# First attention on whole parts of the array, two batches' queries made in the loop, and DVE's copy of the values' result in the first eight groups

**Profiler page.** One profiled execution on the slowest core, in us unless ns is written; L12 is line 12 of the kernel. 1 busy time (PEld: TensorE's weight loads), 2 busy tenths in 40 slices (PEclk: granted clock), 3 DMA queues, 4 the chain that ended last, 5 costly groups with the idle time before them and its releaser, 6 DMA issues.

```text
span 445.4 us, 6298 instructions
## 1 busy us (share of the span) xinstructions
PE 358.9 (81%) x1976; PEld 239.1 (54%) x1977; DVE 234.0 (53%) x721; ACT 162.9 (37%) x258; POOL 148.5 (33%) x174
## 2 busy tenths in 40 slices
PE   3899899988889666699999697414999999999930
PEld 2443333334335343254668686412788888888830
DVE  5784333145214657636325979587355554545516
ACT  4564343432445413232112464120244444444414
POOL 5289600001001210501103312335466666666420
PEclk9996555556558989759999789555799999999985
DMA  6200000000000000700000453100111111112126
GB/s 212 68 2 2 1 4 1 3 0 1 3 1 1 1 0 6 208 1 0 1 1 19 123 151 110 47 2 12 29 49 49 41 47 47 47 41 47 32 65 242
DMA packets 17015, 19.14 MB, mean 43 GB/s; under 512 B 2280, under 2 KB 11968, under 8 KB 16992
## 3 DMA queue, kind: packets, MB, share of 16 engines
q1 hardware_dynamic: 14496, 13.73, 9.8%
q0 software_dynamic: 2496, 5.12, 4.3%
HBM read 14.05 MB, written 4.65 MB: 42 GB/s over the span
## 4 chain that ended last, share of the span: by engine, by line
PE 68%; DVE 21%; DMA 3%; issue 3%; ACT 3%; POOL 1%; SPq 1%; DVEq 0%; POOLq 0%; ACTq 0%
PE ps L1050 55%; PE ps L1490 4%; DVE xn L487 3%; PE ps L1143 3%; DVE stats L475 2%; DVE mx L532 2%; DMA dnT<-y_dram 2%; DVE uplo L707 1%; PE ps L1150 1%; DVE on L544 1%; PE ps L1055 1%; PE ps L1465 1%; DVE x L716 1%; PE ps L1366 1%; DMA x<-in_x_dram 1%
## 5 line engine op out<-in xcount | busy, mean ns | idle before, releaser
L338 POOL TENSOR_SCALAR rstd<-mv 128x4 f32<-128x4 f32 x16 | 4.1, 257 | 193.6 <-DVE mv L478 193.6
L440 POOL DMA_INDIRECT y_dram<-yb,dst_row x39 | 38.4, 984 | 33.4 <-DVE yb L849 33.4
L434 POOL DMA_INDIRECT xg<-xn_dram,src_row x39 | 37.9, 972 | 16.9 <-PE ps L1465 9.4
L939 ACT ACTIVATE ex<-ps 77x1024 f32<-77x1024 f32 x32 | 30.9, 1014 | 33.1 <-PE ps L1050 33.1
L1050 PE MATMUL ps<-dnT,hhT 128*128 x312 | 41.4, 275 | 0.6 <-DVE yb L849 0.6
L1018 ACT ACTIVATE gl<-ps 128x512 f32<-128x512 f32 x39 | 23.3, 597 | 47.4 <-PE ps L1050 47.4
L1050 PEld LDWEIGHTS ps<-dnT,hhT 128*128 128x128 f32 x312 | 37.8, 191 | 4.1 <-issue 0.8
L532 DVE TENSOR_REDUCE mx<-ps 128x4 f32<-128x308 f32 x64 | 28.1, 473 | 21.7 <-PE ps L1050 21.1
L1050 PE MATMUL ps<-uphi,xghi 128*128 x78 | 35.3, 452 | 0.8 <-DVE xghi L835 0.6
L1024 ACT ACTIVATE hhT<-ps 128x512 f32<-128x512 f32 x39 | 23.3, 598 | 31.3 <-PE ps L1490 31.3
L1050 PE MATMUL ps<-kb,qh 128*128 128x308 f32 x64 | 28.2, 506 | 7.1 <-DVE mx L532 6.9
(11 more groups left out here) (207 smaller groups left out, 683.5 us busy)
## 6 DMA issues: line engine op xcount, KB each, us to landing
upn<-in_L_ffn_gate_up_w_dram SPq DMA_DIRECT2D x8, 512.0 KB, 4.3
dnn<-in_L_ffn_down_w_dram SPq DMA_DIRECT2D x8, 256.0 KB, 4.6
dnT<-y_dram SPq DMA_DIRECT2D x4, 512.0 KB, 6.1
xn_dram<-xn SPq DMA_DIRECT2D x4, 256.0 KB, 2.4
out_dram<-x SPq DMA_DIRECT2D x4, 256.0 KB, 2.3
x<-in_x_dram SPq DMA_DIRECT2D x3, 256.0 KB, 3.9
xg<-xn_dram,src_row POOLq DMA_INDIRECT x39, 2.6
y_dram<-yb,dst_row POOLq DMA_INDIRECT x39, 2.3
```

Source lines behind the costliest of these rows:

```text
L434: g.indirect_dma_start(xg[:, k % XR, :], None, xn_dram, bass.IndirectOffsetOnAxis(ap=src_row[:, k:k + 1], axis=0)).then_inc(gathered[k % X ...
L440: g.indirect_dma_start(y_dram, bass.IndirectOffsetOnAxis(ap=dst_row[:, k:k + 1], axis=0), yb[:, k % 2, :], None).then_inc(scattered[k % 2] ...
L939: s.activation(ex[:, p % RING, :, :], ps[0:KEYS, 2 * h:2 * h + 2, :], ACT.Exp, scale=SCALE).then_inc(act_ex, 1)
```

**Starting point.**

| | us |
|---|---|
| three runs: median, lowest, highest | 447.83, 444.09, 448.19 |
| the profiled execution | 447.54 |
| its span in the profile | 445.4 |
| PE, DVE, ACT, POOL busy in the span | 358.9, 234.0, 162.9, 148.5 |
| mean granted clock | 0.803 |

**Reference program.**

```
v, k, q = (feature_map(x) for x in (ctx, ctx, layernorm(x)))    # z = x_h @ fm_w.T + fm_b; [exp(z), exp(-z)]
scores  = einsum('nqhd,nkhd->nhqk', q, k) / sqrt(128)           # 16 heads, 16 features, 512 queries, 77 keys
attn    = softmax(scores)
x       = x + einsum('nhql,nlhd->nqhd', attn, v).reshape(...) @ fc_w.T + fc_b
x       = x + moe0(layernorm(x))      # 8 experts, top 2, and a shared one
x       = x + masked_attention(layernorm(x), ctx)
x       = x + moe1(layernorm(x))      # 8 experts, top 2, tokens gathered into blocks
```

**Modification.**

- Scores use all 32 rows of a part and 128 columns of keys (the 51 beyond the 77 are another batch's keys or zeros), so banks 0 to 3 are written on 128 partitions. The unused rows of the features get the bias `UNUSED`, whose exponential is 0. `Vx` and `ex` get 128 partitions, the ones beyond 77 being cleared once: `Vx`, the tail of `kst` and half of `ex` by POOL, the other half by DVE. Exponentials still read and write 77 partitions.
- The front makes the queries of batches 0 and 1 alone. Those of batches 2 and 3 are made in the loop at g = 3 of batches 0 and 1 (steps 3 and 7), ahead of that step's scores, after the transposes of x at g = 2; the keys' transposes for batches 1, 2 and 3 are at steps 3, 7 and 11. Query exponentials are of 1024 columns in place of 512, but for batch 0. Normalising x of batches 2 and 3 is in the loop at g = 1, statistics of batch 3 at step 0.
- Batch 0's maxima are turned, copied and sent by group (`turn_max0`, `copy_mT0`, one DMA each), the last in step 0 with the last two products. The first scores wait for the first group's DMA.
- The rounding of queries moves from DVE to POOL, and `kb` of batch 0 is made by group.
- DVE copies the values' result out of PSUM for steps 0 to 7, ACT for the others.
- The fills change: there were 34 (16 among the maxima, 4 at transposes, 14 ahead of the loop), now there are 18, 14 of them before and around the first products and four among the maxima.

```diff
+UNUSED = -1.0e4
...
+OT_DVE = 8
...
-        kst = sb("kst", [P, NG, NB * KEYS], at=l0)
+        kst = sb("kst", [P, NG, NB * KEYS + P - KEYS], at=l0)
...
-        Vx = sb("Vx", [KEYS, NB, NG * P], at=l0)
-        ex = sb("ex", [KEYS, RING, 2, SEQ], at=l0)
+        Vx = sb("Vx", [P, NB, NG * P], at=l0)
+        ex = sb("ex", [P, RING, 2, SEQ], at=l0)
...
-            for b in range(NB):
-                sp.wait_ge(act_mT, b + 1)
+            for g in range(NG):
+                sp.wait_ge(act_mT, g + 1)
+                sp.dma_start(qs[FD:P:R, 0, g, :], mT0[:, g, :]).then_inc(shifted[0][g], 16)
+            for b in range(1, NB):
+                sp.wait_ge(act_mT, NG + b)
...
+            g.memset(Vx[:, :, :], 0.0)
+            g.memset(kst[:, :, NB * KEYS:], 0.0).then_inc(pool_zero, 1)
...
+            def round_queries(b, q):
+                if b >= 2:
+                    g.wait_ge(pe_max, HEADS * (b - 1))
+                g.wait_ge(act_qs, NG * b + q + 1)
+                g.tensor_copy(qh[:, b % 2, q, :], qs[:, b, q, :]).then_inc(pool_qh, 1)
...
-            spread_keys(0)
+            for q in range(NG):
+                spread_keys(0, q, q + 1)
+                round_queries(0, q)
             layernorm_rstd(0, 2)
+            spread_keys(1, 0, NG)
+            for q in range(NG):
+                round_queries(1, q)
+            g.memset(ex[:, RING // 2:, :, :], 0.0).then_inc(pool_zero, 1)
             layernorm_rstd(0, 3)
-            g.wait_ge(dve_xn, NB * NI)
-            for b in range(1, NB):
-                spread_keys(b)
+            spread_keys(2, 0, NG)
+            for q in range(NG):
+                round_queries(2, q)
+            spread_keys(3, 0, NG)
             add_bias(0)
             ordered(g.iota(iota8[:, :, :], pattern=[[0, NT], [-1, E0]], base=E0, channel_multiplier=0,
                            allow_small_or_imprecise_dtypes=True))
+            for q in range(NG):
+                round_queries(3, q)
...
+            def copy_oT(G):
+                v.wait_ge(pe_av, G + 1)
+                if G >= 2:
+                    v.wait_ge(pe_T, G - 1)
+                v.tensor_copy(oT[:, G % 2, :], bank[6]).then_inc(dve_oT, 1)
...
+            v.memset(ex[P // 2:P, 0:RING // 2, :, :], 0.0).then_inc(dve_zero, 1)
...
-            round_queries(0)
-            for n in range(0, 6):
+            for n in range(HEADS):
                 max_of(0, n)
-            layernorm_apply(0, 2)
-            for n in range(6, 11):
-                max_of(0, n)
-            layernorm_apply(0, 3)
-            for n in range(11, HEADS):
-                max_of(0, n)
-            round_queries(1)
...
+                if 1 <= G <= OT_DVE:
+                    copy_oT(G - 1)
...
-                if g == NI - 1 and b + 2 < NB:
-                    round_queries(b + 2)
+                if G == 0:
+                    v.wait_ge(ld_x[NB - 1], 16)
+                    layernorm_stats(NB - 1)
+                if g == 1 and b + 2 < NB:
+                    layernorm_apply(0, b + 2)
...
-            for b in range(NB):
-                copy_xT(0, b, bank[0 if b == 0 else 6])
-                copy_vx(b)
-                if b == NB - 1:
-                    copy_mT(0)
-                queries(b)
+            for g in range(NG - 1):
+                keys(g)
+            copy_xT(0, 0, bank[0])
+            keys(NG - 1)
+            for g in range(NG):
+                queries(0, g, 1)
+            copy_xT(0, 1, bank[6])
+            copy_mT0(0)
+            queries(1, 0, 2)
+            copy_mT0(1)
+            queries(1, 2, 2)
+            s.wait_ge(pool_zero, 1)
+            copy_vx(0)
+            copy_mT0(2)
+            s.wait_ge(dve_zero, 1)
...
                 b, g = divmod(G, NG)
+                turned = g == NG - 1 and b + 2 < NB
+                if turned:
+                    queries(b + 2, 0, 2)
+                    queries(b + 2, 2, 2)
+                    copy_vx(b + 1)
...
-                        s.activation(ex[:, p % RING, :, :], ps[0:KEYS, 2 * h:2 * h + 2, :], ACT.Exp, scale=SCALE).then_inc(act_ex, 1)
-                if G >= 1:
+                        s.activation(ex[0:KEYS, p % RING, :, :], ps[0:KEYS, 2 * h:2 * h + 2, :], ACT.Exp, scale=SCALE).then_inc(act_ex, 1)
+                if G == 0:
+                    copy_mT0(NG - 1)
+                if G > OT_DVE:
                     copy_oT(G - 1)
                 if g == 2 and b + 1 < NB:
                     copy_mT(b + 1)
+                if g == 2 and b + 2 < NB:
+                    copy_xT(0, b + 2, bank[5])
+                if g == 3 and b == NB - 2:
+                    copy_vx(NB - 1)
...
+                if b == 0 and i == 0:
+                    pe.wait_ge(pool_kb, g + 1)
+                elif n == 0:
+                    pe.wait_ge(pool_kb, NG + b)
+                if n == 0 and b >= 2:
...
                 if i == 0:
-                    pe.wait_ge(dve_qh, NG * b + g + 1)
...
+            def turn_max0(g):
+                pe.wait_ge(dve_max, NI * (g + 1))
+                if g >= 1:
+                    pe.wait_ge(act_mT, g)
+                for i in range(NI):
+                    ins = pe.transpose(bank[7][0:GH, i * P:(i + 1) * P], mx[:, 0, i, GH * g:GH * g + GH], ident[:, :])
+                ins.then_inc(pe_nmT, 1)
...
                 b, g = divmod(G, NG)
                 pe.wait_ge(shifted[b % 2][g], 16 * (b // 2 + 1))
-                if G >= 1:
+                if G == 0:
+                    pe.wait_ge(act_qs, NG * 2)
+                elif g == NG - 1 and b + 2 < NB:
+                    pe.wait_ge(act_qs, NG * (b + 3))
+                else:
                     pe.wait_ge(act_ex, 2 * G)
-                else:
-                    pe.wait_ge(act_qs, NG * NB)
                 for j in range(GH):
-                    rows = slice(R * j, R * j + FD + 1)
-                    ins = mm(bank[j][0:KEYS, :], kst[rows, g, b * KEYS:(b + 1) * KEYS], qs[rows, b, g, :])
+                    rows = slice(R * j, R * j + R)
+                    ins = mm(bank[j], kst[rows, g, b * KEYS:b * KEYS + P], qs[rows, b, g, :])
                     if j % 2:
                         ins.then_inc(pe_sc, 1)
...
+            def wait_oT(G):
+                if G < OT_DVE:
+                    pe.wait_ge(dve_oT, G + 1)
+                else:
+                    pe.wait_ge(act_oT, G - OT_DVE + 1)
...
             pe.wait_ge(pool_ident, 1)
+            fill(7)
+            pe.wait_ge(ld_l0, 16)
+            pe.wait_ge(ld_ctx, 16)
+            spread(ctxT, slice(0, NB * KEYS), NB * KEYS, 3).then_inc(pe_kz, 1)
+            fill(2)
+            transpose_xn(0, 0, bank[0])
+            fill(2)
+            pe.wait_ge(act_kst, 1)
+            queries(0)
+            fill(3)
             pe.wait_ge(act_kst, NG)
-            transpose_xn(0, 0, bank[0])
-            turn_keys(0)
-            queries(0)
-            pe.wait_ge(act_vx, 1)
             transpose_xn(0, 1, bank[6])
             for n in range(0, 6):
-                fill(1)
+                if n < 4:
+                    fill(1)
                 max_job(0, n)
-            turn_keys(1)
...
             queries(1)
-            for n in range(6, 11):
-                fill(1)
+            max_job(0, 7)
+            turn_keys(0)
+            for n in range(8, 10):
                 max_job(0, n)
-            pe.wait_ge(act_vx, 2)
-            transpose_xn(0, 2, bank[6])
-            fill(2)
-            turn_keys(2)
-            queries(2)
-            for n in range(11, HEADS):
-                fill(1)
+            turn_max0(1)
+            for n in range(10, 14):
                 max_job(0, n)
-            turn_max(0)
-            pe.wait_ge(act_vx, 3)
-            transpose_xn(0, 3, bank[6])
-            fill(2)
-            turn_keys(3)
-            queries(3)
-            fill(14)
+            turn_max0(2)
...
+                turned = g == NG - 1 and b + 2 < NB
+                if turned:
+                    queries(b + 2)
+                elif G < STEPS:
                     scores(G)
+                if G == 0:
+                    for n in range(14, HEADS):
+                        max_job(0, n)
+                    turn_max0(NG - 1)
                 if b + 1 < NB:
                     for n in range(MAX_SPLIT[g][0], MAX_SPLIT[g][1]):
                         max_job(b + 1, n)
@@ -1226,11 +1301,18 @@
                     values(G - 1)
                 if G >= 2:
                     turn_values(G - 2)
+                if turned:
+                    turn_keys(b + 1)
+                    scores(G)
                 if b + 1 < NB:
                     for n in range(MAX_SPLIT[g][1], MAX_SPLIT[g][2]):
                         max_job(b + 1, n)
                     if g == 2:
                         turn_max(b + 1)
+                        if b + 2 < NB:
+                            transpose_xn(0, b + 2, bank[5])
+                    if g == 3 and b + 2 == NB:
+                        turn_keys(NB - 1)
...
```

(58 more changed lines are left out.)

50 lines of the change are left out of this document (26 added, 24 removed).

**Forecast.** PE at the 1.2 GHz level was taken to bound the loop. Loop start 13.5 us earlier, at 21.2, plus a 98.8 us loop put last values at 120.0 for 151.70: 447.5 - 31.7 = 415.8, so 416 us, range 403 to 436.

**Effect.** The kernel now needs 4.3% less time.

| | before | after |
|---|---|---|
| runs: median (lowest to highest), us | 447.16 (444.09 to 448.19) | 428.21 (426.20 to 432.68) |
| the profiled execution, us | 447.54 | 432.68 |
| its span | 445.4 | 430.5 |
| first scores of the loop | 34.76 | 21.57 |
| last values of the loop | 151.70 | 129.02 |

The kernel is faster: ratio 0.9572, 95% interval 0.9503 to 0.9641, 19 us. Forecast were 416 us and a range of 403 to 436.

A forecast was written before the change was run, and what follows sets the result against it.

The forecast's parts named there:

- the main case: Whole kernel: loop at the upper clock nearly throughout, 416 us, own range 406 to 427, chance 0.55.
- the rival of an alternating clock: Loop: the clock falls in steps with few products and returns, half the loop low, 434 us, chance 0.17.
- The bound and the clock: First attention's loop: PE bounds it at 1.2 GHz; covering whole parts of the array lifts the clock.
- The front: Before the loop: shorter chain puts first scores at 21.2 us for 34.76, 13.5 us earlier.
- The loop at full clock: Loop by batch: 24.9, 25.4, 24.4, 3 for POOL and 21.1, summing to 98.8 us.
- The loop runs at the upper level nearly throughout: Loop: padded scores and values cover all of the array, so full clock from the loop's start in most slices.
- Behind it nothing is changed: After the loop's last values: same work, so the 31.7 us saved by then stay saved.
- POOL's late tables: Group 9: rounding of batch 3 delays POOL's rstd to 84.5, DVE asks near 80.5; 3 us added (0 to 6).
- DVE's copy: Loop, groups 0 to 7: values' copy on DVE, 0.69 us; no gain, 0.7 in steps awaiting the last maximum.

The follow-up runs named there:

- a1_oldparts: Changed kernel with scores again on 17 rows by 77 columns and values on 77 rows: 447.84, 449.86, 438.6 and 451.43 us.
- b1_partsonly: Kernel before with whole parts of the array alone, its front, queries and ACT copies kept: 416.17 us, ratio 0.9286.
- b4_loopfill: Changed kernel with fills in the loop's first two steps and five behind the scores of steps 3 and 7: 426.13 us, ratio 0.9537.
- b2_both: Changed kernel with POOL's tables ahead of rounding batch 3's queries and ACT copying in all steps: 425.79 us, ratio 0.9549.
- b3_latefill: b2_both with three fill matmuls before each of four transposes of batch 3's x in the first mixture of experts: 422.48 us, ratio 0.9461.
- a2_otact: Changed kernel with ACT copying the values' result out of PSUM in all 16 steps: 425.67 us, ratio 0.9498.
- c4_parts_dve: Kernel before with whole parts, and DVE in place of ACT copying the values' result in steps 0 to 7: 420.70 us, ratio 0.9437.
- c1_parts_late: Kernel before with whole parts, plus four fills before each of four transposes of batch 3's x in the first mixture of experts: 411.08 us, ratio 0.9220.
- a0_after: The changed kernel itself, run once more without edits: 428.94 us, ratio 0.9553.
- a3_pool: Changed kernel with POOL's tables and mask work ahead of the rounding of batch 3's queries: 418.91 us, ratio 0.9316.
- c3_values: Kernel before with whole parts for the values alone, scores again 17 rows by 77 columns: 434.72 and 425.98 us.
- c2_scores: Kernel before with whole parts for the scores alone, values again on 77 rows: 415.79 and 425.98 us.

**Why the prediction was right, and where its sum failed.**

The direction, the mechanism and the range held. The 416 us did not: the time is 12 us above it, outside the main case's own range by 1, and inside the range only because that reached to the rival of an alternating clock. Step by step:

- **The bound and the clock** were right. Whole parts lift the clock, shown from both sides: taken out of the changed kernel, its time rises by 10 to 22 us, with 99 us of the loop at 0.50 (a1_oldparts); put alone into the old one, they give 30 us (b1_partsonly). PE was 88% busy in 99 us at 0.50, and 73% busy in 36 us at 1.00. The Trainium skill (TensorE: Matmul & The Clock Gate, Part 1, The HAM clock gate) has the gate follow how busy TensorE is; by busy time alone the trace does not agree, since these 88% were at the lower level and these 73% at the upper one.
- **The front** was sized right, 21.57 for a forecast of 21.2, by two errors that cancel. The first reduce came at 13.91 and not 12.3, since DVE's normalisation ran at 0.61 us apiece beside POOL's rounding, for 0.28; the work among the maxima cost less than the 2 us. POOL's rounding is 0.62 us, within the bounds of 0.51 and 0.96. The reduce didn't wait for it: the first product stands behind the transposes of batch 1's x, which wait for DVE.
- **The loop at full clock** was forecast at 98.8; b4_loopfill measured 98.84 at 0.97. By batch it is 25.15, 25.37, 27.30 and 21.02 us for 24.9, 25.4, 24.4 + 3 and 21.1. The sums by batch held; that the total agrees to 0.04 is luck, since this kernel has fills of its own and was at half clock for 7 us. Full-size scores take 1.14 us, 0.04 more than before, where the forecast put nothing.
- **"The loop runs at the upper level nearly throughout"** failed: in the profile of after 34 us of it were at half clock, and the loop was 107.45, 8.6 more than forecast. In steps 0 to 7 it cost 59.97 us for the 50.52 of b4_loopfill. I had counted what the loop's steady steps cover, and not its first two, which have no values yet and wait for DVE's maxima; but whether the clock falls there differs between executions of the same code (b2_both, b3_latefill), so that account isn't shown. The median run is 4.5 us shorter than the profiled one; if all of that lies in the loop, the miss there is about 4 in the median, an estimate.
- **"Behind it nothing is changed"** was true of the code and wrong of the time: 301.5 us for 293.7, with PE busy 237.91 for 230.12. This miss of 7.8 us is as large as the loop's. It is the same work at another clock, below.
- **POOL's late tables**: DVE waited 1.15 us where 3 was added. The whole price is larger than the wait: a maximum then waited 2.18 us and the clock fell, for 3.6 us in after and 6 to 7 in a2_otact and b4_loopfill. Steps 8 to 11 took 26.46 to 27.36 us with it and 23.69 without (b1_partsonly, b2_both), so 2.8 to 3.7 us: right in place and size, by a path with a fall of the clock in it that the sum didn't name. (The time of POOL's rstd adds up to 84.8, not 84.5, which changes nothing.)
- **DVE's copy**: forecast without gain, and with 0.7 us in the chain of some steps. It costs nothing: step 4 takes 5.61 us with it and 5.58 without (c4_parts_dve, b1_partsonly). The forecast of 5.6 for this step had the 0.7 in it, so its other terms were 0.7 short; that they cancel is luck.

The balance of the two profiled executions: 31.7 forecast, less 0.4 for the front, 8.6 for the loop and 7.8 behind it, is 14.9, which is 447.54 - 432.68. With 4 instead of 8.6 for the loop it is 19.5; the medians differ by 19.

**The half of the forecast that hid a loss.** I set the 13.5 us that the front gives against nothing, because the loop's added work was inside my 24.9 and 25.4. Set against whole parts alone it shows. Front: 36.73 - 21.41 = 15.3 us shorter with the moved queries (13.9 against the 35.34 of c1_parts_late, whose front is the same work without the 3.4 us at half clock that b1_partsonly had). Steps 0 to 7, at full clock in both: 50.52 - 37.67 = 12.9 us longer (b4_loopfill, b1_partsonly). In the front a query product lies beside maxima that DVE paces; in the loop the queries, their exponentials and the scores are a chain, in which PE waits up to 0.85 us for the queries' exponentials (after, 78.31) and up to 2.11 for the scores' (after, 53.51). So at full clock moving the queries brings 1 to 2.4 us, an estimate from one execution of each, and not 13.5. Steps 8 to 11 lose 3.6 us in b4_loopfill by POOL's order. That the whole change is 12 us slower than whole parts alone is made up of this, of the clock's falls in steps 0 to 7, and of 5.5 us more behind the loop in the profiles.

**Behind the loop.** The timeline of the first mixture of experts, in after and then in whole parts alone:

```profile
176.18 2.08 PE L1100 MATMUL ps<-pack,hg 128*128 128x128 f32 x8
...
179.34 2.08 PE L1100 MATMUL ps<-pack,hg 128*128 128x128 f32 x8
...
182.50 2.08 PE L1100 MATMUL ps<-pack,hg 128*128 128x128 f32 x8
```

```profile
166.55 1.94 PE L1062 MATMUL ps<-pack,hg 128*128 128x128 f32 x8
...
169.10 1.16 PE L1062 MATMUL ps<-pack,hg 128*128 128x128 f32 x8
```

The eight products on `hg` for a tile of tokens are 2.08 us in after and stay so for the whole batch; in whole parts alone the clock rises during the first tile and the next takes 1.16. Fall to rise is about 27 us in after, a0_after, a2_otact, a3_pool, b2_both and c3_values and 30.7 in b4_loopfill, against 13.5 or 13.6 in the kernel before, whole parts alone, a1_oldparts and c4_parts_dve and 10.2 in c2_scores. PE was busy 27.50 of 27.50 us at 0.50. Nothing in the work differs, and b1_partsonly and b4_loopfill start these products 1.7 us apart (166.55 and 168.25). The changed front and loop aren't what decides: c3_values has the old ones and the long stretch, a1_oldparts the changed ones and the short. With fills ahead of it the stretch was 20.5 us in both kernels, shorter than in b2_both and longer than in b1_partsonly, and a gain in time isn't shown for either. What decides between the two is not shown.

**What to carry to other kernels.**

Where the profile shows TensorE busy at half clock, look at how many rows and columns of the array the matmuls cover: widening an operand to whole parts, zeros and all, costs next to nothing of the stream (1.14 us for 1.10) and was worth 30 us here; widening either of the two products alone already gave 12 to 31. Make the one edit alone before adding rearrangements to it: moving work out of a front that is paced by another engine into a loop whose steps are a chain gave 14 to 15 us and took 13. Moving one engine's work out of one wait can put it beside another engine's and cost as much there (POOL's tables: 3.7 us won in steps 8 to 11, 3.0 lost in steps 4 to 7). And take more than one profile before a fall of the clock is put down to the work around it. A change that shifts a program in time can cost microseconds in a stage that it doesn't touch, so compare what lies behind the edit too.

**What of the hardware had not been expected.**

- A busy PE at half clock can persist: 99.0 us at 0.50 with 87.3 busy (a1_oldparts), 27.5 us at 0.50 with 27.50 busy (after).
- The same code can hold the clock in one execution and lose it in another: steps 0 to 3 took 25.49 us in b2_both, with 3.4 us at half clock, and 31.91 in b3_latefill, with 23.5 us from 27 on.
- Identical work behind the loop took 293.7 to 303.6 us: 293.7 (before), 296.0 (whole parts alone), 301.5 (after), 303.6 (b4_loopfill), with PE busy 230.1, 232.7, 237.9 and 239.2.
- Four DVE normalisations of 128x128 took 1.1 us alone, 2.43 us beside POOL's products and casts (after), and 5.16 us around POOL's mask of 4.39 us (a3_pool).
